# Hand-written orders for the start, the seam and the end of a one-core attention and FFN kernel, a new PSUM layout of the FFN, and v copied by ScalarE

## The chip, the cores and the metric

The kernel runs on 1 core of a Trainium2 chip. The metric is the time of one execution on the device in microseconds (us). An execution has a span (first to last instruction of the profile) and a little time around it.

## The reference

4096 tokens of width 128 (16 sequences of 256) go through one post-layernorm block. The attention is a linear recurrence with gates, for 2 heads of 64:

```python
q, k, v = heads(Wq), heads(Wk), heads(Wv)
k = k / jnp.maximum(jnp.linalg.norm(k, axis=-1, keepdims=True), 1e-12)
gamma = sigmoid(Wg * k + bg); lam = sigmoid(Wl * k + bl); rho = (1.0 - lam) * gamma
# for each token: S = rho * S + (1 - rho) * outer(v, k);  y = einsum('bhv,bhvk->bhk', q, S)
x = layernorm(x + y @ Wo.T)
# fp4_linear(x, w): both rounded in blocks of 16 to the grid 0 .5 1 1.5 2 3 4 6, times the block's max / 6
h = silu(fp4_linear(x, w_gate)) * fp4_linear(x, w_up)
x = layernorm(x + fp4_linear(h, w_down))          # widths 128 -> 352 -> 128
```

All is fp32.

## The kernel before

Five engines run programs of their own and meet only at semaphores; `after(eng, name, count)` is such a wait. Each engine works its program strictly in order, so the order in which the steps are written down for an engine is the schedule.

**Attention** works in 8 groups of 512 tokens (2 sequences). The recurrence is solved in tiles of 128 tokens: running sums of the logarithms of the gates (`cum`, four scans, line 798), the sums centred by their middle value (`mid`, line 804, `cent`, line 826), exponentials of these (`fall`, `grow`, `anchor`), scores v^T q masked by `causal` (`mask`, lines 766 to 768), and products with the transposed `u_sb`. One call of `step(j, ...)` on an engine does the work of several groups: group j's projections and key norm, group j-1's gates, scans and scores, group j-2's products, group j-3's output projection, residual and statistics, group j-4's normalisation. Thus on VectorE (DVE) a step begins with the residual of j-3, then has the scans of j-1 (line 798), a mask, `mid`, the normalisation of j-4 (line 817), `cent`, `kn` (line 832), `yT` (line 839), `wr` (line 849), the copy of v out of PSUM (line 856) and a mask. GpSimd (POOL) adds the two gate logarithms (`log_inv`, line 1020) once the scans are done, then multiplies `wr` by `grow` (line 1026) and by `anchor` (line 1031).

**The FFN** works in 16 pairs of 128-token tiles with `step2(j, ...)`: block maxima, scales and rounding of x for pair j, gate and up products for j-1, the normalisation of h for j-2, its rounding for j-3, transposes for j-4, the down product for j-5, the output norm for j-5 to j-7. DVE's part for one step2 runs from the block maximum of x (line 890) to that of h (line 945). ScalarE (ACT) has the squares that give the rounding step, copies out of PSUM, silu and the output norm; POOL has the final rounding of h (line 1074), the products with the scales (lines 1052, 1058) and the small norms.

**The orders.** `all_steps` (line 231) writes steps 0 to 3, a loop for steps 4 to 7, then the seam: step2(0), step(8), step(9), step(10), step2(1), step(11); `ffn_steps` goes on with step2(2) to step2(7), a loop for 8 to 15 and step2(16) to step2(22). Every engine uses this one order. At step2(16) DVE also has `judge_reach`, some 15 tiny instructions that decide whether a slow fallback path must run (it does not, here).

**The weights** of the FFN are rounded in the shadow of the first steps: maxima and scales on DVE (`weight_scales`), one product on POOL (line 1035, step 0), two integer steps on DVE (`weight_magic`, lines 726, 728, step 1), an addition, a subtraction and a product on POOL (lines 1038, 1041, 1045; steps 1 to 3), each over 1152 columns.

**The loads** are all issued by SyncE (SP) one after another: projection weights, x of group 0, constants, gate columns, x of group 1, and the rest. TensorE (PE) waits for the projection weights, the gate columns and the constants before its first product.

**PSUM** has 8 banks. In the FFN gate uses 0 and 1, the two up buffers 4 and 5, and 2 and 3; the transposes of h 6 and 7; the transposed x bank 6 and the down product bank 7.

Of the kernel before, what the change touches and what calls it, by code (L numbers as in the profile page):

```python
# [36 lines left out]
EXP_BITS = 0x7F800000  # L37
ROUND_GAIN = 1.5 * 2.0 ** 22
# [22 lines left out]
def postln_block(nc, xT_d, x_d, wqkv_d, wo_d, gates_d, wg_d, wu_d, wd_d, const_d, out_d):  # L61
    ctx = ExitStack()
    with ctx:
# [3 lines left out]
        def sem(name):  # L67
# [9 lines left out]
        ones = sb("ones", [P, 1])  # L77
        log_floor = sb("log_floor", [P, 1])
# [7 lines left out]
        w_c = sb("w_c", [P, 9, P])  # L86
# [59 lines left out]
        block_max = sb("block_max", [P, NB])  # L146
# [32 lines left out]
        ps_up = [ps[:, 4:6, 0:FF], ps[:, 2:4, 0:FF]]  # L179
        ps_max = [ps[:, b, FF:FF + NB] for b in (4, 2)]  # L180
        ps_inv = [ps[:, b, FF + NB:FF + 2 * NB] for b in (4, 2)]
        ps_ht = ps[:, 6:8, 0:3 * P]
        ps_xt = ps[:, 6, 0:PT * P]
        ps_dn = ps[:, 7, 0:PT * (P + 2)].rearrange("p (t n) -> p t n", t=PT)

        names = """loaded_w loaded_wo loaded_c loaded_x0 loaded_x1 loaded_xr loaded_xtok loaded_ffn pads setup
            k_proj q_proj v_proj k_summed scored0 scored1 u_turned y_summed o_proj
            q_copied k_squared ss_logged k_rnormed gates_exp gates_logged rho_done fall_done grow_done
# [22 lines left out]
        def cols(buf, p):  # L211
            return buf[:, p, :]
# [18 lines left out]
        def all_steps(eng, step, step2):  # L231

            for j in range(4):
                step(j, j % 2, j // 2)
            with eng.Fori(2, GROUPS // 2) as i:
                step(2 * i, 0, i)
                step(2 * i + 1, 1, i)  # L240
            step2(0, 0, 0)
            step(GROUPS, 0, GROUPS // 2)
            step(GROUPS + 1, 1, GROUPS // 2)
            step(GROUPS + 2, 0, GROUPS // 2 + 1)
            step2(1, 1, 0)
            step(GROUPS + 3, 1, GROUPS // 2 + 1)
            ffn_steps(eng, step2, 2)

        def live(j, lag):
            return not isinstance(j, int) or lag <= j < GROUPS + lag  # L250

        def ffn_steps(eng, step, first=0):


# [885 lines left out]
```

## Time and profile before

| what | value |
|---|---|
| median of 3 runs | 225.99 us (224.22 to 226.78) |
| profiled execution | 226.88 us, span 225.1 us |
| busy: PE / DVE / ACT / POOL | 178.2 / 183.7 / 161.4 / 120.8 us |
| mean granted TensorE clock | 0.933 of 2.4 GHz |

The profiled execution has 1.8 us outside its span. Busy time counts overlapping instructions of an engine once; DVE's instructions overlap their neighbours by some 0.08 us, so that a 512-column one with a duration of 0.68 us costs 0.60 us in a row of them.

### The profile page before, as it was taken

To read this page: it belongs to the slowest core of one execution; us is meant where nothing else is said; L and a number is where in the kernel's file an instruction comes from. 1 tells how busy PE (TensorE), PEld (TensorE's weight loads), DVE (VectorE), ACT (ScalarE), POOL (GpSimd) and SP (SyncE) were. 2 spreads that over 40 slices of the span, in tenths; PEclk is the share of its full clock that TensorE was granted. 3 is DMA by queue.
4 is the path that set the end of the run, shared out by engine and by line. 5 is a ranking of instruction groups with operands and counts; after the bars stand their busy time and mean duration, and the time that the engine had idled before them with its cause. 6 is when DMAs were issued, how large, how long until landed. Compare 5 with 4: busy or idle time off the path is not lost.

```text
span 225.1 us, 3807 instructions
## 1 busy us (share of the span) xinstructions
PE 178.2 (79%) x1019; PEld 122.4 (54%) x1019; DVE 183.7 (82%) x460; ACT 161.4 (72%) x350; POOL 120.8 (54%) x152
## 2 busy tenths in 40 slices
PE   0797799988999995858546799999898989877750
PEld 0133357654656663747323377777676767666640
DVE  0039999999999998983869999999999999999100
ACT  2155869696888876543055578999999999988772
POOL 0004564656527343552031656777878788859941
PEclk9999679999999999785958799999999999999997
DMA  5994000000000000000000000000000000000112
GB/s 178 322 305 118 0 0 4 0 1 3 0 0 0 0 0 1 4 0 0 0 0 0 0 0 6 21 5 24 23 23 23 23 23 23 23 23 25 38 40 55
DMA packets 7332, 7.52 MB, mean 33 GB/s; under 512 B 592, under 2 KB 5904, under 8 KB 7184
## 3 DMA queue, kind: packets, MB, share of 16 engines
q1 hardware_dynamic: 7312, 7.29, 10.7%
q8 instruction: 8, 0.13, 0.2%
q14 instruction: 12, 0.10, 0.1%
HBM read 5.20 MB, written 2.10 MB: 32 GB/s over the span
## 4 chain that ended last, share of the span: by engine, by line
DVE 57%; issue 16%; PE 13%; ACT 7%; DMA 2%; POOL 1%; DVEq 1%; SPq 1%; ACTq 0%; POOLq 0%
DVE cum L798 6%; DVE ps L943 6%; DVE ps L930 5%; DVE a_sb L766 3%; DVE x L817 3%; DVE mid L804 3%; DVE stats L788 2%; DVE x_norm L924 2%; DVE ps L890 2%; DVE ps L945 2%; DVE wr L849 2%; DVE x_sum L934 2%; DVE block_inv L928 2%; PE ps L459 2%; DVE v_sb L856 2%
## 5 line engine op out<-in xcount | busy, mean ns | idle before, releaser
L1074 POOL TENSOR_TENSOR h_round<-h_magic,h_sum 128x704 f32<-128x704 f32 x16 | 26.8, 1677 | 6.9 <-DVE h_sum L912 6.7
L459 PE MATMUL ps<-wdT,hqT 128*128 128x130 f32 (+1 forms) x192 | 27.1, 276 | 2.0 <-ACT hqT L658 2.0
L459 PEld LDWEIGHTS ps<-wdT,hqT 128*128 128x128 f32 (+1 forms) x192 | 25.0, 190 | 5.4 <-ACT hqT L658 2.6
L1052 POOL TENSOR_TENSOR b_q<-x_round,block_scale 128x256 f32<-128x256 f32 x16 | 9.9, 620 | 32.1 <-DVE x_round L937 32.1
L1026 POOL TENSOR_TENSOR u_sb<-wr,grow 128x256 f32<-128x256 f32 x16 | 11.3, 730 | 27.6 <-DVE wr L849 24.7
L486 PE MATMUL ps<-wgT,xqT 128*128 128x352 f32 x64 | 24.4, 508 | 1.4 <-ACT xqT L645 1.4
L490 PE MATMUL ps<-wuT,xqT 128*128 128x352 f32 x64 | 22.6, 478 | 0.7 <-DVE h_sum L912 0.7
L1058 POOL TENSOR_TENSOR b_q<-h_round,block_scale 128x704 f32<-128x704 f32 x16 | 22.2, 1385 | 0.2
L450 PE MATMUL ps<-consts,b_q 128*128 128x128 f32 (+1 forms) x96 | 13.9, 281 | 9.8 <-POOL b_q L1058 8.1
L361 PE MATMUL ps<-xT,wqkv 128*128 128x512 f32 (+1 forms) x16 | 11.5, 811 | 9.4 <-DMA gates<-gate_cols 6.0
L798 DVE TENSOR_TENSOR_SCAN cum<-log_gates 128x128 f32<-128x128 f32 x32 | 17.8, 617 | 0.7 <-ACT log_gates L550 0.4
L490 PEld LDWEIGHTS ps<-wuT,xqT 128*128 128x128 f32 x64 | 13.0, 204 | 8.8 <-issue 1.7
L662 ACT ACTIVATE x_step<-x_norm 128x256 bf16<-128x256 f32 x16 | 6.7, 417 | 15.2 <-DVE x_norm L924 15.2
L450 PEld LDWEIGHTS ps<-consts,b_q 128*128 128x128 f32 (+1 forms) x96 | 10.0, 136 | 13.4 <-POOL b_q L1058 13.4
L943 DVE TENSOR_TENSOR ps<-silu,ps 128x704 f32<-128x704 f32 x16 | 14.2, 890 | 1.7 <-ACT silu L667 1.2
L912 DVE TENSOR_TENSOR h_sum<-h_magic,ps 128x704 f32<-128x704 f32 x16 | 14.1, 879 | 1.9 <-ACT h_magic L634 1.9
L486 PEld LDWEIGHTS ps<-wgT,xqT 128*128 128x128 f32 x64 | 11.9, 207 | 6.2 <-ACT xqT L645 2.3
L930 DVE TENSOR_TENSOR ps<-ps,block_inv 128x704 f32<-128x704 f32 x16 | 14.4, 899 | 0.5
L945 DVE TENSOR_REDUCE ps<-ps 128x44 f32<-128x704 f32 x16 | 14.4, 899 | 0.5
L658 ACT COPY hqT<-ps 128x384 f32<-128x384 f32 x32 | 13.6, 476 | 1.5 <-PE ps L450 1.3
L634 ACT ACTIVATE h_magic<-h_step,step_base 128x704 f32<-128x704 bf16 x16 | 14.1, 882 | 0.5
L624 ACT ACTIVATE y_out<-res,shift,rstd 128x128 f32<-128x128 f32 x32 | 13.9, 484 | 0.6 <-POOL shift L1068 0.6
(136 smaller groups left out, 518.1 us busy)
## 6 DMA issues: line engine op xcount, KB each, us to landing
out<-y_out SPq DMA_DIRECT2D x16, 128.0 KB, 1.8
xT<-x_by_feature SPq DMA_DIRECT2D x1, 1536.0 KB, 7.9
xT<-x_by_feature SPq DMA_DIRECT2D x2, 256.0 KB, 3.5
wqkv<-w_qkv SPq DMA_DIRECT2D x1, 192.0 KB, 2.4
consts<-const SPq DMA_DIRECT2D x1, 192.0 KB, 4.2
w_raw<-w_down SPq DMA_DIRECT2D x1, 176.0 KB, 3.9
w_raw<-w_gate SPq DMA_DIRECT2D x1, 128.0 KB, 3.3
w_raw<-w_up SPq DMA_DIRECT2D x1, 128.0 KB, 3.2
```

The source lines that it names most:

```text
L450: mm = pe.transpose(ps_ht[0:rows, t, c * P:(c + 1) * P], b_q[:, p, t * FF + at:t * FF + at + rows], ident)
L459: pe.matmul(ps_dn[:, t, :], hqT[0:rows, o, t, c, :], wdT[0:rows, c, :], start=(c == 0), stop=False, skip_group_check=True)
L486: mm = pe.matmul(ps_g[:, t, :], xqT[:, o, t, :], wgT[:, :], start=True, stop=True)
L490: mm = pe.matmul(ps_up[o][:, t, :], xqT[:, o, t, :], wuT[:, :], start=True, stop=True)
L634: nc.scalar.activation(h_magic[:, :, :], h_step[:, :, :], ACT.Identity, bias=step_base[:, 0:1]).then_inc(S["h_based"], 1)
L798: last = v.tensor_tensor_scan(cum[:, tile], log_gates[:, 0, tile], log_gates[:, 1, tile], 0.0, ALU.add, ALU.add)
L912: v.tensor_tensor(h_sum[:, :, :], h_magic[:, :, :], ps_up[o], ALU.add).then_inc(S["h_summed"], 1)
L930: v.tensor_tensor(tile_blocks(ps_up[p]), tile_blocks(ps_up[p]), over_tile_blocks(block_inv[:, 0:HB]), ALU.mult).then_inc(S["h_normed"], 1)
L943: v.tensor_tensor(ps_up[o], silu[:, o], ps_up[o], ALU.mult).then_inc(S["hidden"], 1)
L945: v.tensor_reduce(tiles(ps_max[o][:, 0:HB]), tile_blocks(ps_up[o]), AX.X, ALU.max, apply_absolute_value=True).then_inc(S["amaxed"], 1)
L1058: gp.tensor_tensor(blocks(b_q[:, o, 0:HW]), blocks(h_round[:, :]), over_blocks(block_scale[:, o, 0:HB]), ALU.mult).then_inc(S["h_quantised ...
L1074: gp.tensor_tensor(h_round[:, :], h_magic[:, :, :].rearrange("p t f -> p (t f)"), h_sum[:, :, :].rearrange("p t f -> p (t f)"), ALU.subtra ...
```

## The change

Every engine gets an order of its own, written out instruction by instruction, for attention steps 0 to 3, for the seam (from the end of step 7 to FFN step 6), and for the last FFN steps. Between them stand `step(j, p)` for j from 4 to 7 and `step2` for j from 7 to 15.

- **Start.** x of group 0 and of group 1, the up weight and the down weight are issued by ACT instead of SP. PE first runs eight bf16 products of 512 columns on a zeroed tile `warm`, then waits for the projection weights alone. The constants are waited for at the head sums, the gate columns on ACT and DVE.
- **Weights.** The product by the inverse scale moves from POOL to DVE (`norm_w`); the integer steps and POOL's addition and subtraction are replaced by one square on ACT (`square_w`) and two scalar_tensor_tensor on DVE (`sum_w`, `round_w`). POOL keeps the last product (`quantise_w`).
- **Attention step.** v is copied by ACT (`copy_v`). The order within a step changes, and `y_sums` and `o_proj` both belong to group j-3; `scan(j)`, `tail`, `mark`, `middle` and `gaps` of group j stand at the end of DVE's step j. On POOL a step is `grow_u(j-2)`, `root_var(j-4)`, `sum_logs(j-1)`.
- **Seam.** The remaining attention work of groups 4 to 7 and the first six FFN pairs are interleaved. `mean_w` reads the copied down weight in SBUF. The transposes of x for pairs 0 and 1 go to banks 4 and 6.
- **FFN.** The up buffers are banks 4, 5 and 6, 7; the transposes of h use banks 2 and 3, shared with the transposed x (bank 2) and the down product (bank 3). Semaphores are split (`gated`/`upped`, `x_amaxed`/`h_amaxed`, `h_turned1`/`h_turned0`).
- **End.** The rounding and the scaling of pair 15's h are done by DVE; `judge_reach` comes after them, `count_far` after the last down product.

```diff
-            sp.dma_start(xT[:, 0, :], xT_d[:, 0:GW]).then_inc(S["loaded_x0"], 16)
-            pe.wait_ge(S["loaded_w"], 32)
-            pe.wait_ge(S["loaded_c"], 16)
+            pe.wait_ge(S["warm"], 1)
+            for _ in range(8):
+                pe.matmul(ps[:, 3, :], warm[:, 0:P], warm[:, :], start=True, stop=True)
+            pe.wait_ge(S["loaded_w"], 16)
...
+            act.dma_start(xT[:, 0, :], xT_d[:, 0:GW]).then_inc(S["loaded_x0"], 16)
+            act.dma_start(w_raw[:, 3:5, :], wu_d[0:2 * P, :].rearrange("(c p) k -> p c k", p=P)).then_inc(S["loaded_ffn"], 16)
+            act.wait_ge(S["pads"], 1)
+            act.dma_start(w_raw[:, 6:9, :].rearrange("p c k -> p (c k)")[:, 0:FF], wd_d).then_inc(S["loaded_ffn"], 16)
+            act.dma_start(xT[:, 1, :], xT_d[:, GW:2 * GW]).then_inc(S["loaded_x1"], 16)
...
+            def step(j, p):              # PE
+                y_sums(j - 3, o)
+                k_proj(j, p)
+                scores(j - 2, p, 0)
+                o_proj(j - 3, o)
+                scores(j - 1, o, 1)
+                sum_squares(j, p)
+                turn_u(j - 2, p)
+                v_proj(j, p)
+                q_proj(j, p)
...
+            def step(j, p):              # ACT
+                exp_rho(j - 2, p)
+                exp_grow(j - 2, p)
+                exp_anchor(j - 2, p)
+                exp_lam(j - 1, o)
+                square_k(j, p)
+                log_decay(j - 1, o)
+                cross(j - 2, p, 0)
+                cross(j - 1, o, 1)
+                log_ss(j, p)
+                copy_u(j - 2, p)
+                root_k(j, p)
+                exp_fall(j - 2, p)
+                copy_v(j, p)
+                copy_q(j, p)
+                exp_gam(j, p)
...
+            def step(j, p):              # DVE
+                statistics(j - 3, o)
+                after(dve, "stat_done", j - 2)
+                norm_k(j, p)
+                aggregate(j - 3, o)
+                centre(j - 1, o)
+                norm_x1(j - 4, p)
+                fall_y(j - 2, p)
+                write(j - 1, o)
+                mask(j - 1, o, 0)
+                residual(j - 2, p)
+                mask(j, p, 1)
+                scan(j, p)
+                tail(j, p)
+                mark(j, p)
+                middle(j, p)
+                gaps(j, p)
...
+            max_w()                      # DVE, steps 0 and 1 of the explicit start
+            norm_k(0, 0)
+            pad_w()
+            invert_w()
+            norm_w()
+            scan(0, 0)
+            mark(0, 0)
+            middle(0, 0)
+            tail(0, 0)
+            mask(0, 0, 1)
+            centre(0, 0)
+            mask(0, 0, 0)
+            norm_k(1, 1)
+            gaps(0, 0)
+            write(0, 0)
+            mask(1, 1, 1)
+            sum_w()
+            round_w()
+            norm_k(2, 0)
+            scan(1, 1)
...
+            square_k(0, 0)               # ACT, explicit start
+            log_ss(0, 0)
+            root_k(0, 0)
+            copy_v(0, 0)
+            exp_gam(0, 0)
+            exp_lam(0, 0)
+            copy_q(0, 0)
+            log_decay(0, 0)
+            square_k(1, 1)
+            square_w()
...
+            sum_logs(0, 0)               # POOL, explicit start
+            grow_u(0, 0)
+            quantise_w()
+            sum_logs(1, 1)
...
+            pad(16, 0)                   # DVE, end
+            invert_h(14, 0)
+            scale(16, 0)
+            sum_h(13, 1)
+            norm_h(14, 0)
+            product(15, 1)
+            max_h(15, 1)
+            sum_h(14, 0)
+            pad(17, 1)
+            invert_h(15, 1)
+            scale(17, 1)
+            norm_h(15, 1)
+            sum_h(15, 1)
+            round_h(15, 1)
+            quantise_h(15, 1)
+            judge_reach()
+            tell_far()
```

## Rows read from the trace of the kernel before

**Rows 1.** A stretch: PE, PEld, DVE, ACT, POOL busy, PEclk, DMA, GB/s.

```profile
70.00:84.00 14.00, 13.89 (x104) 9.26 (x103) 13.93 (x45) 12.14 (x23) 6.74 (x8) 1.00 0.00 0
```

**Rows 2.** The chain that ended last, in order of time, from the first product.

```profile
6.04 2.09 PE ps L361 x2
...
11.00 0.70 ACT ss_log L558
...
18.93 3.08 DVE cum L798 x4
```

**Rows 3.** ACT by line: Ln of the gates, one exponential, copy of q.

```profile
L550 ACT ACTIVATE log_gates<-e_gates,ones 128x1024 f32<-128x1024 f32 x8 | 9.1, 1138 | 0.0
...
L598 ACT ACTIVATE e_gates<-kn,gates 128x512 f32<-128x512 f32 x8 | 6.4, 802 | 0.0
...
L589 ACT COPY q_sb<-ps 128x512 f32<-128x512 f32 x8 | 4.6, 580 | 1.4 <-PE ps L395 1.4
```

**Rows 4.** DMA issues: size and median time to landing in us.

```profile
xT<-x_by_feature SPq DMA_DIRECT2D x2, 256.0 KB, 3.5
```

**Rows 5.** Engines by time, steps 3 and 4: scans beside weight steps.

```profile
38.98 2.63 POOL L1041 TENSOR_TENSOR w_raw<-w_t,w_c 128x1152 f32<-128x1152 f32 x1
...
39.86 2.97 DVE L798 TENSOR_TENSOR_SCAN cum<-log_gates 128x128 f32<-128x128 f32 x4
...
50.18 2.50 DVE L798 TENSOR_TENSOR_SCAN cum<-log_gates 128x128 f32<-128x128 f32 x4
```

**Rows 6.** DVE by line: all scans.

```profile
L798 DVE TENSOR_TENSOR_SCAN cum<-log_gates 128x128 f32<-128x128 f32 x32 | 17.8, 617 | 0.7 <-ACT log_gates L550 0.4
```

**Rows 7.** All engines by time, steps 5 and 6.

```profile
60.70 1.37 DVE L798 TENSOR_TENSOR_SCAN cum<-log_gates 128x128 f32<-128x128 f32 x4
...
62.23 1.27 POOL L1020 TENSOR_TENSOR log_inv<-log_gates 128x512 f32<-128x512 f32 x1 [0.66 <-DVE cum L798]
...
62.57 0.97 DVE L804 TENSOR_SCALAR mid<-cum 128x4 f32<-128x4 f32 x1
...
67.28 0.68 DVE L856 COPY v_sb<-ps 128x512 f32<-128x512 f32 x1
67.58 1.42 POOL L1026 TENSOR_TENSOR u_sb<-wr,grow 128x256 f32<-128x256 f32 x2 [4.08 <-DVE wr L849]
...
69.08 0.63 POOL L1031 TENSOR_TENSOR u_sb<-u_sb,anchor 128x256 f32<-128x256 f32 x1
...
70.10 1.37 DVE L798 TENSOR_TENSOR_SCAN cum<-log_gates 128x128 f32<-128x128 f32 x4
```

**Rows 8.** PE by time: two successive v projections, PE busy throughout between them.

```profile
35.03 1.13 PE L416 MATMUL ps<-xT,wqkv 128*128 128x512 f32 x2
...
44.04 1.12 PE L416 MATMUL ps<-xT,wqkv 128*128 128x512 f32 x2
```

**Rows 9.** DVE's busy time and PEclk, last scan's end to step 7.

```profile
93.10:146.75 53.65, 45.59 (x123) 0.82 0.01 4
```

**Rows 10.** DVE by time in the seam, the idle time before it in brackets.

```profile
105.52 0.69 DVE L839 SCALAR_TENSOR_TENSOR yT<-ps,fall 128x512 f32<-128x512 f32 x1 [3.11 <-PE ps L409]
```

**Rows 11.** The chain that ended last: FFN loop, and DVE in step 16.

```profile
149.15 0.90 DVE ps L930
...
155.01 0.90 DVE ps L930
...
199.13 0.43 DVE spans L737
...
201.39 0.89 DVE h_sum L912
```

**Rows 12.** All engines by time, from the last rounding of h to the end.

```profile
209.99 0.89 DVE L912 TENSOR_TENSOR h_sum<-h_magic,ps 128x704 f32<-128x704 f32 x1 [1.87 <-ACT h_magic L634]
...
212.85 1.38 POOL L1058 TENSOR_TENSOR b_q<-h_round,block_scale 128x704 f32<-128x704 f32 x1
...
220.82 0.88 ACT L624 ACTIVATE y_out<-res,shift,rstd 128x128 f32<-128x128 f32 x2 [0.58 <-POOL shift L1068]
```

More of the change, by code:

```diff
@@ L659, in step2 @@
                 if live2(j, 0):
[L660 to L662 removed]
+                    square_x(j, p)
                 if live2(j, 1):
[L664 to L667 removed]
@@ new lines, in _ @@
+            scan(0, 0)
[13 more added lines that the diff above has]
+            scan(1, 1)
+            middle(1, 1)
+            tail(1, 1)
+            fall_y(0, 0)
+            centre(1, 1)
+            mask(1, 1, 0)
@@ new lines, in _ @@
+            gaps(1, 1)
+            write(1, 1)
+            residual(0, 0)
+            mask(2, 0, 1)
+            mark(1, 1)
+            scan(2, 0)
+            tail(2, 0)
+            middle(2, 0)
+            gaps(2, 0)
+            mark(2, 0)
+            statistics(0, 0)
+            norm_k(3, 1)
+            aggregate(0, 0)
+            centre(2, 0)
+            fall_y(1, 1)
+            write(2, 0)
+            mask(2, 0, 0)
+            residual(1, 1)
+            mask(3, 1, 1)
+            scan(3, 1)
@@ new lines, in _ @@
+            tail(3, 1)
+            mark(3, 1)
+            middle(3, 1)
+            gaps(3, 1)
+            for j in range(4, GROUPS):
+                step(j, j % 2)
+            max_x(0, 0)
+            centre(7, 1)
+            pad(0, 0)
+            max_x(1, 1)
+            invert_x(0, 0)
+            pad(1, 1)
+            scale(0, 0)
+            norm_x(0, 0)
+            mask(7, 1, 0)
+            sum_x(0, 0)
+            invert_x(1, 1)
+            round_x(0, 0)
+            norm_x(1, 1)
@@ new lines, in _ @@
+            scale(1, 1)
+            fall_y(6, 0)
+            statistics(5, 1)
+            sum_x(1, 1)
+            norm_x1(4, 0)
+            round_x(1, 1)
+            aggregate(5, 1)
+            residual(6, 0)
+            write(7, 1)
+            statistics(6, 0)
+            product(0, 0)
+            aggregate(6, 0)
+            max_h(0, 0)
+            mean_w()
+            product(1, 1)
+            max_x(2, 0)
+            norm_x1(5, 1)
+            pad(2, 0)
+            max_h(1, 1)
@@ new lines, in step2 @@
+                if live2(j, 5):
+                    root_out(j - 5, o)
+                if live2(j, 2) and not late(j - 2):
+                    round_h(j - 2, p)
+            sum_logs(0, 0)
+            grow_u(0, 0)
+            quantise_w()
+            sum_logs(1, 1)
+            grow_u(1, 1)
+            sum_logs(2, 0)
+            for j in range(4, GROUPS):
+                step(j, j % 2)
+            grow_u(6, 0)
+            root_var(4, 0)
+            quantise_x(0, 0)
+            sum_logs(7, 1)
```

1421 lines of the change are left out of this document (892 added, 529 removed).

## The prediction

> **What bounds the kernel now.** I read the busy table by stretch first. In the attention loop DVE is busy 13.93 of 14 us and PE 13.89 at the high clock, ACT only 12.14 [rows 1]. So two engines are nearly full there. DVE sets the pace: a step takes 9.40 us from scan to scan [rows 7]. But PE's own work for a step is 9.01 us, seen where it had nothing to wait for [rows 8]. Whatever DVE sheds, a step can shrink by 0.4 us only. Second, DVE's busy table for the seam, 93.1 us (end of the last scans) to 146.75 (start of FFN step 7): 45.59 of 53.65 us busy, so 8.06 idle [rows 9]; the timeline shows gaps such as one of 3.11 us behind PE [rows 10], while PE's granted clock averages 0.82, a mix of its two levels (1.2 and 2.4 GHz) [rows 9]. Third, the chain in FFN steps: the same DVE line comes back after 5.86 us [rows 11], DVE being on the chain throughout. Fourth, the chain at both ends: 18.93 us pass before the first scans, and they last until 22.01 [rows 2]; from the last sum of h at 209.99 to 225.1 there are 15.1 us [rows 12]. Idle time of DVE at the start, in the seam and at the end is what an order can win.
>
> **Start, to the end of group 0's scans.** Before, 22.01 us. The first product starts at 6.04, released by the last of four queued loads; now it needs the projection weights (first on SP, and the smaller) and x (first on ACT's queue), 3.5 us from issue to landing [rows 4]; issued within 0.8 to 1.2 us, x lands by 4.3 to 4.7. I take 4.7. The chain to the end of the log (11.70) is 5.66 us and stays [rows 2]. After it come an exponential (0.73, the span of two such links less the gap), the product with k (0.68, priced as the 512-column DVE row), two exponentials at 0.80, the copy of q at 0.58 and the Ln at 1.14 [rows 3, 7]: 4.7 us, 10.4 in all. The three projections that used to stand between (11.74 to some 17.2) are off the path. Two of its products took 2.09 us at the low clock where the same shape takes 1.13 at the high one [rows 2, 8]; if the eight products on `warm` lift the clock, 1.9 come off: 8.5. The scans take 1.37 instead of 3.08, since POOL's weight product no longer runs beside them [rows 2, 7]. 4.7 + 8.5 + 1.4 = 14.6, a gain of 7.4 us, or 5.5 with a cold PE.
>
> No row has a bf16 product. Eight of them cost nothing if they end before x lands; at the fp32 price of 2.09 us each they would hold PE until 17.8, 13 us late. I take them as hidden: fp32 runs as two recorded pieces a product [rows 2], bf16 must be less, and the wait for x covers 3.6 us. The Trainium skill ("TensorE: Matmul & The Clock Gate", section "Wait — 56ns, not 53.3ns?") gives 427 ns each when cold; by it they would take an estimated 3.4 us.
>
> **Groups 1 to 3.** Before, from 22.01 to the end of group 3's scans at 52.68 (50.18 + 2.50 [rows 5]), 30.7 us. The scans' total is 17.8 us where eight times 1.37 is 11.0, so 6.9 us were spent waiting [rows 6, 7]. Where it went the timeline shows: a scan that starts at 39.86 beside a POOL weight instruction ends 1.2 us after that one does (41.61) [rows 5]. 1.7 of the 6.9 is counted above; 5.2 fall here. They go, because POOL's weight work shrinks to one product; that one (2.2 us by its sister's length, less 0.7 of head start) still stands beside group 1's scans: +1.5. Three v copies leave DVE: -1.8. Three 1152-column DVE passes replace two integer ones: +1.5 (between 0.9 and 2.0). On the other side the early start finds the pipeline empty: Ln of group 1 waits behind the copy of the transposed u of group 0, so scans 0 and 1 are a latency chain of about 13 us instead of 10. I charge 2.6 for it. Sum -1.4, ends -5 (no such wait) and +1.
>
> **Steps 4 to 7.** The v copy frees 0.60 us of DVE a step (0.68 less overlap) [rows 7] and costs ACT 0.50 to 0.58 (the q copy's price [rows 3]); ACT rises from 12.14/14 of 9.4 = 8.15 to 8.7 us, under DVE's. Against it stands the new place of two instructions. `mid` works on 4 columns yet takes 0.97 us: it ends at 63.54 where POOL's `log_inv` ends at 63.50 [rows 7]. Before, a mask of 0.6 us ran in that shadow. Now `middle` comes 0.2 us after the scans, right when `sum_logs` starts: it waits 1.2 us instead of 0.8, +0.4. `grow_u` starts 0.2 us behind `write` and lasts with its second product until 2.3 us behind it (67.58 to 69.71) [rows 7]; now only two masks and the residual (1.8 us) lie between `write` and the scans, so the scans wait some 0.3 us, +0.3. And `residual` and `mask(j, 1)` follow PE's `o_proj` and `scores` closely; +0.2 to +0.4. Sum: -0.6 + 0.4 + 0.3 + 0.1 = about +0.1 at half of the last, so 9.5 us a step; ends 9.0 (PE's floor) and 10.0 (all waits in full). Four steps: +0.4, ends -1.6 and +2.4.
>
> The Trainium skill ("GPSIMD Engine Reference", section "Specifications") says that POOL shares its SBUF interfaces with VectorE, and that this bites DVE instructions in a two-port mode or with two SBUF inputs. The trace agrees: `mid` is of the first sort, the scans of the second. The rule speaks against the change's new order, and is a rival below.
>
> **Seam, 93.1 to 146.75.** Before step 7 DVE had already done FFN pair 0's rounding, 2.8 us, which now falls into the seam; so scans end 2.8 earlier and the seam is 2.8 longer: nothing in sum. DVE's other work is the same (+0.4 for `middle`). Of 8.06 us idle I keep 2.5: gaps like that behind PE [rows 10] are filled, since `fall_y(7)` now has two products and two maxima of h ahead of it, and silu of pair 0 comes 6 us of DVE work after its rounding. What is late next is PE: from the last q projection to pair 5's up product it has some 37 us of work at the high clock (three times y, scores and output projection at 9.0 a group less the projections, six gate and up pairs, three sets of transposes, two down products) in 51 us. -5.2, ends -7.5 and 0.
>
> **FFN steps 7 to 15** keep their DVE instructions, order and lengths; banks are only renamed, with the same sharing (x transposed with half of h, down with the other half). 0, ends -2 and +2.
>
> **End.** At step 16 `judge_reach` held up the sum of pair 13 by 2.2 us (199.13 to 201.39 [rows 11]) and with it PE's last up product; the product of silu and up then also waits for silu, so 1.4 of it come back. The last rounding and scaling took POOL from 210.9 to 214.23 [rows 12]; on DVE two passes of 0.89 [rows 12] take 1.9: -1.4. ACT's order in the last steps holds this back or helps by 1. -2.8, ends -5 and -0.5. `judge_reach` now lies beside the copies and the down product of pair 15, which last 8 us: nothing.
>
> **Sum** against the profiled execution: -7.4 - 1.4 + 0.4 - 5.2 + 0 - 2.8 = -16.4; span 225.1 to 208.7, time 226.88 to 210.5. The median shown is 0.9 lower than that execution: 209.6 us.
>
> **Rivals.** (1) PE's floor paces the attention: waits for POOL fall into PE's shadow, steps take 9.0 (-2.0 against 9.5), groups 1 to 3 gain 1 more, the seam keeps 1 us idle: 205. For it: 13.89 of 14 busy [rows 1]. Chance 0.17. (2) The clock stays low: with pauses at the start PE is cold through group 0 (+1.9), and in the seam, where 37 us of work in 51 leave pauses, half of it at the low level adds up to 18 us of PE of which DVE sees some 4: 215.5. For it: 0.82 over the old seam [rows 9]; against it, 1.00 where PE is busy [rows 1]. Chance 0.18. (3) The shared interface bites in full, 10.0 a step and +1.5 in groups 1 to 3: 213. Chance 0.13. (4) The hand-written seam does not do what it says: an engine stands at an instruction written too early, and idle remains as it was (+5.6) with a cold start (+1.9): 217. With it I count the `warm` products at the fp32 price (222). Chance 0.07. (5) Slower than before: in every attention step POOL's `grow_u` pair falls fully on the scans (2.1), `log_inv` on `middle` (1.2), and each of `centre` and `write`, which read two SBUF tiles, on another POOL instruction of 1.3; the step is then 8.0 + 0.5 + 2.1 + 1.2 + 2.6 = 14.4. Over seven steps, against 9.5, +34: 244. It decides from 11.8 a step on. Against it: POOL is busy only 6.74 of 14 us [rows 1], so they can't all collide. Chance 0.03. The forecast itself (206.5 to 212.5) keeps 0.42.
>
> **Range.** 8 in 10: from 203.5, which leaves out the best ends together, to 217, which leaves out (5) and half of (4). Two executions of this kernel differ by 1%, and less than that can't be told from no change. Faster by over 1% (under 223.7): all but (5) and a tail: 0.94; within 1%: 0.03; slower: 0.03.
>
> **What the profile after would show.** First product at 4.3 to 5 us, with 1.1 rather than 2.1 us; first scans ended by 14 to 16; DVE scans of group 3 ended by 44, of group 7 by 80 to 83; steps of 9.0 to 10.0; `middle` still near 1.2 us; scans over 1.37; DVE idle in the seam under 4 us; FFN steps of 5.8 to 5.9; 22 to 23 us from the last max of h in the loop to the end. The prediction is wrong above all if the seam's PE clock falls, or if a wait that I took for covered paces the attention steps.

## The result, and the profile after

| | before | after |
|---|---|---|
| median | 225.62 us (224.22 to 226.78) | 208.31 us (208.17 to 208.78) |
| after / before | | 0.924, 95% interval 0.918 to 0.930 |
| span of the profiled execution | 225.1 us | 206.4 us |
| mean granted TensorE clock | 0.933 | 0.975 |

The forecast was 209.6 us (span 208.7). Its stages came out within 1.1 us, except for one: the seam gave 4.3 us more than I had written down.

The page of the changed kernel, DVE's busy tenths and the clock in 40 slices of 5.2 us, and the group of the scans:

```profile
DVE  1386898899999999999959999999999999977620
...
PEclk9999999999999999999759999999999999999996
...
L1132 DVE TENSOR_TENSOR_SCAN cum<-log_gates 128x128 f32<-128x128 f32 x32 | 12.1, 438 | 1.7 <-ACT log_gates L698 1.7
```

Between the start and the last FFN steps DVE falls under 8 tenths in one slice only, the 21st, and there the clock has its dip. All scans take 12.1 us where they took 17.8 [rows 6].

**Start.** Engines by time:

```profile
1.20 3.60 PE L331 MATMUL ps<-warm 128*128 128x512 bf16 x8 [1.20 <-DVE warm L1024]
...
4.65 1.30 PE L341 MATMUL ps<-xT,wqkv 128*128 128x512 f32 x2
...
8.52 1.35 DVE L1046 TENSOR_REDUCE w_pad<-w_raw 128x72 f32<-128x1152 f32 x1 [2.44 <-DMA w_raw<-w_up]
...
9.79 0.68 DVE L1118 SCALAR_TENSOR_TENSOR kn<-k_rn,ps 128x512 f32<-128x512 f32 x1
...
13.63 1.37 DVE L1132 TENSOR_TENSOR_SCAN cum<-log_gates 128x128 f32<-128x128 f32 x4 [0.80 <-ACT log_gates L698]
```

The eight `warm` products end at 4.80, 0.15 us after the first fp32 product was sent; group 0's scans end at 15.00, where they had ended at 22.01 [rows 2]. Between them stands `max_w`, which waits for the up weight and holds `kn` back until 9.79.

**Group 1's scans** beside the one weight product left on POOL:

```profile
24.18 2.16 POOL L1605 TENSOR_TENSOR w_q<-w_raw,w_scale 128x1152 f32<-128x1152 f32 x1 [2.69 <-DVE w_raw L1069]
...
25.26 2.31 DVE L1132 TENSOR_TENSOR_SCAN cum<-log_gates 128x128 f32<-128x128 f32 x4 [0.45 <-ACT log_gates L698]
```

0.94 us over the 1.37 that they need, the same pattern as in [rows 5]. Group 3's scans end at 43.36.

**A step of the attention**, groups 5 and 6:

```profile
61.16 1.36 DVE L1132 TENSOR_TENSOR_SCAN cum<-log_gates 128x128 f32<-128x128 f32 x4
...
62.69 1.31 POOL L1581 TENSOR_TENSOR log_inv<-log_gates 128x512 f32<-128x512 f32 x1
62.71 0.16 DVE L1138 TENSOR_SCALAR mid<-cum 128x4 f32<-128x4 f32 x1
62.78 1.24 DVE L1153 TENSOR_TENSOR gap<-gap_tail,cum 128x2 f32<-128x2 f32 x1
...
63.94 0.86 DVE L1196 BATCH_NORM_STATS2 stats<-res 128x6 f32<-128x128 f32 x4
...
70.74 1.36 DVE L1132 TENSOR_TENSOR_SCAN cum<-log_gates 128x128 f32<-128x128 f32 x4
```

9.58 us from scans to scans, 9.40 before [rows 7]. `mid` slips in ahead of `log_inv` and takes 0.16 us instead of 0.97; the next instruction, `gap`, has two columns to work on and stands for 1.24 us, until `log_inv` ends.

**Seam.** The stretch from the last scans (81.66) to FFN step 7 (128.64), columns PE, PEld, DVE, ACT, POOL busy, clock; then PE and DVE by time where DVE waits:

```profile
81.66:128.64 46.98, 35.92 (x207) 25.41 (x207) 44.12 (x133) 28.17 (x61) 25.07 (x30) 0.93 0.01 4
```

```profile
98.49 1.16 PE L405 MATMUL ps<-wo,yT 128*128 128x128 f32 x8 [1.33 <-DVE yT L1178]
101.72 0.69 PE L442 MATMUL ps<-consts,b_q 128*128 128x128 f32 x2 [2.07 <-POOL b_q L1611]
102.87 2.71 PE L453 MATMUL ps<-wgT,xqT 128*128 128x352 f32 x4 [0.46 <-ACT xqT L765]
105.38 2.38 PE L465 MATMUL ps<-wuT,xqT 128*128 128x352 f32 x4
...
107.87 0.90 DVE L1264 TENSOR_TENSOR ps<-silu,ps 128x704 f32<-128x704 f32 x1 [2.52 <-PE ps L465]
```

2.86 us idle, 8.06 before [rows 9]. After pauses of 1.33 and 2.07 us PE ran at its lower level (1.2 GHz): the gate products took 2.71 us, and the silu product waited 2.52 us for the up products. Everywhere else in the seam the clock is at 2.4 GHz, and the same four products take 1.35 to 1.45.

**FFN steps.** Nine steps from 128.64 to 182.2: 5.95 us each. In the kernel before, the same nine took 5.83 each (one of its loop steps, 5.86: [rows 11]). One step by time:

```profile
154.76 0.42 DVE L1275 RECIPROCAL block_inv<-ps 128x44 f32<-128x44 f32 x1
155.22 0.90 DVE L1281 TENSOR_TENSOR ps<-ps,block_inv 128x704 f32<-128x704 f32 x1
156.03 0.42 DVE L1252 SCALAR_TENSOR_TENSOR x_sum<-x_step,x_norm 128x256 f32<-128x256 bf16 x1
...
156.82 0.89 DVE L1264 TENSOR_TENSOR ps<-silu,ps 128x704 f32<-128x704 f32 x1
157.75 0.90 DVE L1268 TENSOR_REDUCE ps<-ps 128x44 f32<-128x704 f32 x1
158.55 0.42 DVE L1217 TENSOR_REDUCE ps<-x 128x16 f32 x1
```

An instruction that needs the one just before it starts after that one's end (157.75 behind 156.82 + 0.89); one that doesn't starts before it (158.55 behind 157.75 + 0.90). The difference is 0.12 us.

**End.** The silu product of pair 15, then the last pair's sum and scaling:

```profile
186.04 0.90 DVE L1264 TENSOR_TENSOR ps<-silu,ps 128x704 f32<-128x704 f32 x1 [1.48 <-ACT silu L770]
...
192.60 0.89 DVE L1287 TENSOR_TENSOR h_sum<-h_magic,ps 128x704 f32<-128x704 f32 x1 [2.35 <-ACT h_magic L780]
...
194.45 0.89 DVE L1300 TENSOR_TENSOR b_q<-h_round,block_scale 128x704 f32<-128x704 f32 x1
```

From the sum's start to the span's end: 13.8 us, 15.1 before [rows 12].

### The profile page after: what moved, and what is told of

Read it like the earlier page. It is cut to its first block, busy times and chain, and to the rows that moved or that the text cites. A ratio compares the mean times of both kernels' runs of the same rounds, so it can differ in the third digit from the quotient of the medians.

```text
span 206.4 us, 3869 instructions
## 1 busy us (share of the span) xinstructions
PE 168.7 (82%) x1027; PEld 116.5 (56%) x1027; DVE 175.3 (85%) x456; ACT 164.9 (80%) x359; POOL 112.2 (54%) x147
## 4 chain that ended last, share of the span: by engine, by line
DVE 39%; issue 20%; PE 19%; ACT 12%; DMA 3%; POOL 2%; SPq 1%; DVEq 1%; ACTq 0%; POOLq 0%
DVE ps L1264 5%; PE ps L496 4%; DVE ps L1268 3%; PE ps L465 3%; DVE x L1209 3%; DVE x_sum L1252 3%; PE ps L453 3%; DMA w_raw<-w_up 3%; DVE cum L1132 3%; DVE stats L1196 2%; PE ps L405 2%; DVE a_sb L1170 2%; DVE ps L1217 2%; ACT k_rn L672 2%; DVE block_inv L1275 2%
## 5 line engine op out<-in xcount | busy, mean ns | idle before, releaser
L1617 POOL TENSOR_TENSOR h_round<-h_magic,h_sum 128x704 f32<-128x704 f32 x15 | 25.2, 1680 | 5.0 <-DVE h_sum L1287 3.8
L453 PE MATMUL ps<-wgT,xqT 128*128 128x352 f32 x64 | 23.4, 489 | 2.6 <-ACT xqT L765 2.6
L1624 POOL TENSOR_TENSOR b_q<-h_round,block_scale 128x704 f32<-128x704 f32 x15 | 20.8, 1387 | 0.4
L1581 POOL TENSOR_TENSOR log_inv<-log_gates 128x512 f32<-128x512 f32 x8 | 10.3, 1293 | 18.1 <-DVE cum L1132 18.1
L770 ACT ACTIVATE silu<-ps 128x704 f32<-128x704 f32 x16 | 12.1, 754 | 6.1 <-PE ps L453 5.9
L465 PEld LDWEIGHTS ps<-wuT,xqT 128*128 128x128 f32 x64 | 12.5, 199 | 7.5 <-issue 1.8
L453 PEld LDWEIGHTS ps<-wgT,xqT 128*128 128x128 f32 x64 | 11.4, 198 | 7.6 <-ACT xqT L765 4.0
L1268 DVE TENSOR_REDUCE ps<-ps 128x44 f32<-128x704 f32 x16 | 14.3, 892 | 0.3
L810 ACT ACTIVATE y_out<-res,shift,rstd 128x128 f32<-128x128 f32 x32 | 13.9, 485 | 0.6 <-POOL shift L1634 0.6
L474 PE MATMUL ps<-consts,b_q 128*128 128x128 f32 (+1 forms) x48 | 8.4, 284 | 6.4 <-POOL b_q L1624 5.5
L1132 DVE TENSOR_TENSOR_SCAN cum<-log_gates 128x128 f32<-128x128 f32 x32 | 12.1, 438 | 1.7 <-ACT log_gates L698 1.7
L775 ACT ACTIVATE h_step<-ps 128x704 bf16<-128x704 f32 x16 | 12.0, 748 | 1.6 <-DVE ps L1281 1.6
```

The lines of the kernel that those rows point to most:

```text
L453: mm = pe.matmul(ps_g[:, t, :], xqT[:, p, t, :], wgT[:, :], start=True, stop=True)
L465: mm = pe.matmul(ps_up[p][:, t, :], xqT[:, p, t, :], wuT[:, :], start=True, stop=True)
L810: last = nc.scalar.activation(y_out[:, p, t, :], res2[:, p, t, 0:P], ACT.Identity, scale=rstd2[:, p, t:t + 1], bias=shift2[:, p, t:t + 1])
L1132: last = v.tensor_tensor_scan(cum[:, tile], log_gates[:, 0, tile], log_gates[:, 1, tile], 0.0, ALU.add, ALU.add)
L1268: v.tensor_reduce(tiles(ps_max[p][:, 0:HB]), tile_blocks(ps_up[p]), AX.X, ALU.max, apply_absolute_value=True).then_inc(S["h_amaxed"], 1)
L1617: gp.tensor_tensor(h_round[:, :], h_magic[:, :, :].rearrange("p t f -> p (t f)"), h_sum[:, :, :].rearrange("p t f -> p (t f)"), ALU.subtra ...
```

## The experiments

Each kernel is the changed kernel with one edit. It was timed against the kernel before on the same chip, so ratios compare best; the changed kernel itself has 0.9239 and, in a second series, 0.9235. "Against after" below is the difference of the ratio from 0.9237, times 226.3 us; the interval of a ratio is about ±0.004 (±0.9 us), and the 0.9237 has one of its own, so that I estimate ±1.2 us for a difference: one below that is not told from none.

| run | edit | median us | ratio | against after |
|---|---|---|---|---|
| e9_same | none | 208.78 | 0.9235 | 0 |
| e1_no_warm | no `warm` products | 209.35 | 0.9243 | +0.1 |
| e4_loads_sp | loads on SP | 210.65 | 0.9285 | +1.1 |
| e3_v_on_dve | v copy on DVE | 212.02 | 0.9351 | +2.6 |
| e2_gaps_late | `gaps` after `centre` | 205.71 | 0.9090 | -3.3 |
| e5_filler | spare products in the seam | 206.36 | 0.9133 | -2.4 |
| e11_products_late | `fall_y(7)` first | 212.99 | 0.9407 | +3.8 |
| e6_ffn_order | FFN order, many swaps | 215.96 | 0.9578 | +7.7 |
| e12_invert_first | FFN order, one swap | 206.75 | 0.9123 | -2.6 |
| e7_round_pool | last rounding on POOL | 210.36 | 0.9330 | +2.1 |
| e8_drain_order | other order at the end | 211.42 | 0.9354 | +2.6 |
| e10_gaps_filler | e2 and e5 together | 203.76 | 0.8999 | -5.4 |

### The start

```diff
             pe.wait_ge(S["warm"], 1)
-            for _ in range(8):
-                pe.matmul(ps[:, 3, :], warm[:, 0:P], warm[:, :], start=True, stop=True)
```

> The changed kernel without the eight bf16 products on `warm`. My theory: the products end at 4.8 us, as x lands, and cost nothing; they only lift TensorE's clock. Without them the first fp32 products run at the low level (2.1 instead of 1.1 us), two of them are on the chain to the first scans, group 0's scans end at 16.9 instead of 15.0, and most of that 1.9 us stays to the end: 210 us. Rival: the pauses of group 0's chain (PE waits for squares, logs and exponentials) let the clock fall anyway, or the time is absorbed in groups 1 to 3, where VectorE has work in store: within 0.5 us of the changed kernel.

```profile
4.38 2.04 PE L339 MATMUL ps<-xT,wqkv 128*128 128x512 f32 x2 [4.38 <-DMA xT<-x_by_feature]
...
14.68 1.37 DVE L1130 TENSOR_TENSOR_SCAN cum<-log_gates 128x128 f32<-128x128 f32 x4 [0.80 <-ACT log_gates L696]
```

Without the `warm` products the first two fp32 products take 2.04 us each. With them the second takes 1.10 in all twelve profiled executions, but the first is not sure to be fast: 1.30 us in the first profile of the changed kernel, 1.92 in that of e9_same, from 1.02 to 2.04 in the twelve. (The granted clock reads 1.00 over this stretch in every run, also where a product takes 2.04 us; here the level is read off the durations.) And the scans come only 1.05 us later than in the first profile of the changed kernel (0.4 to 0.8 later than in the other runs that leave the loads alone, which begin them at 13.9 to 14.3), because `max_w` had held `kn` until 9.79 and part of the delay falls into that wait; and without the `warm` products the first one starts 0.27 us earlier. Of the 1.9 us that I had put on the clock, the time shows 0.1, which is no difference that can be told.

```diff
-            act.dma_start(xT[:, 0, :], ...)      # and w_up, w_down, x of group 1
+            sp.dma_start(xT[:, 0, :], ...)       # all on SP, in the old order
```

> The changed kernel with all loads issued by SP in the order of the kernel before (x of group 0 second). My theory: the first product starts 0.7 us later than its 4.65 us, because its two loads queue behind each other and a third follows; the up and down weights land 1 to 2 us later, which delays `max_w` and with it `norm_k` of group 0, which stands behind it on VectorE. Together +1.5 us (0.7 to 3): 209.8. Rival: the start is bound by the landing time of a single load and the queue does not matter: within 0.3 us.

```profile
4.45 1.02 PE L345 MATMUL ps<-xT,wqkv 128*128 128x512 f32 x2
...
10.13 1.35 DVE L1045 TENSOR_REDUCE w_pad<-w_raw 128x72 f32<-128x1152 f32 x1 [3.96 <-DMA w_raw<-w_down]
11.40 0.68 DVE L1117 SCALAR_TENSOR_TENSOR kn<-k_rn,ps 128x512 f32<-128x512 f32 x1
```

The times say +1.1, which by itself is not quite told from none (its runs go from 208.35 to 213.60 us); the trace has the first scans 1.0 to 1.6 us later than in the runs that leave the loads alone (15.24). So the size is about as expected, but my reason was half wrong. The first product is not later at all (4.45). The split of the loads pays through the weights: they are the last loads, `max_w` waits for them until 10.13, and `kn` stands behind it, 1.6 us later than in the first profile of the changed kernel.

### The attention step

```diff
-                copy_v(j, p)          # ACT, groups 4 to 7
...
                 norm_x1(j - 4, p)
+                copy_v(j, p)          # DVE
                 fall_y(j - 2, p)
```

> The changed kernel with the v copy of groups 4 to 7 back on VectorE, between `norm_x1` and `fall_y`. My theory, VectorE paces the steps: +0.6 us a step, 9.58 to 10.2, so +2.4 us: 210.7. Rival 1, TensorE's 9.0 us pace them: less than +0.5 us. Rival 2, ScalarE sheds 0.55 us a step and its exponentials come earlier, which gives back part of it: +1 us.

```profile
58.71 0.68 DVE L1177 COPY v_sb<-ps 128x512 f32<-128x512 f32 x1
...
68.88 0.68 DVE L1177 COPY v_sb<-ps 128x512 f32<-128x512 f32 x1
```

10.17 us a step, +0.59, for an instruction that costs 0.60 in a row of them. (The last step, which passes into the seam, takes 10.89 instead of 9.38, and the seam after it is 1.1 shorter.) DVE paces these steps; PE has 0.6 us of slack in them and ACT more.

```diff
                 middle(j, p)
-                gaps(j, p)
...
                 centre(j - 1, o)
+                gaps(j - 1, o)
```

> The changed kernel with `gaps` (a 2-column VectorE instruction that reads two SBUF operands and stands for 1.24 us while GpSimd's `log_inv` runs) moved behind `centre` of the next step, for groups 2 to 7. Theory A (the stall belongs to the instruction): the statistics, one SBUF operand each, run in GpSimd's shadow, VectorE sheds 1.1 us a step, and PE's own 9.0 us become the floor: steps of 9.0 to 9.1 instead of 9.58, groups 2 and 3 also 0.5 to 1 shorter, in all -3 us: 205.5. Theory B (GpSimd holds VectorE's access whatever comes next): `statistics` takes 1.9 instead of 0.86 us, steps stay at 9.58: 208.3. Theory C: the scans then wait for TensorE or ScalarE as before, since a step is bound elsewhere: 208.3 with idle time on VectorE instead of a stall.

DVE and POOL by time, then the busy time of a stretch of the loop (PE first, DVE third):

```profile
60.30 1.36 DVE L1132 TENSOR_TENSOR_SCAN cum<-log_gates 128x128 f32<-128x128 f32 x4
...
61.83 1.31 POOL L1581 TENSOR_TENSOR log_inv<-log_gates 128x512 f32<-128x512 f32 x1 [0.62 <-DVE cum L1132]
61.85 0.16 DVE L1138 TENSOR_SCALAR mid<-cum 128x4 f32<-128x4 f32 x1
61.92 0.86 DVE L1196 BATCH_NORM_STATS2 stats<-res 128x6 f32<-128x128 f32 x4
...
64.35 0.16 DVE L1153 TENSOR_TENSOR gap<-gap_tail,cum 128x2 f32<-128x2 f32 x1
...
69.31 1.04 DVE L1132 TENSOR_TENSOR_SCAN cum<-log_gates 128x128 f32<-128x128 f32 x3
```

```profile
60.00:74.00 14.00, 14.00 (x100) 9.05 (x100) 13.15 (x49) 13.12 (x26) 6.97 (x9) 1.00 0.01 2
```

Theory A, to the number. The statistics run their 0.86 us in full beside `log_inv`, `gap` takes 0.16, and a step takes 9.01 us: PE busy 14.00 of 14 us. So the wait is the instruction's and not DVE's: with POOL at work, what waits is what reads two operands from SBUF (or is a `mid` with one, which was caught in the kernel before). And PE's 9.0 us [rows 8] is the floor that I had named. The Trainium skill ("GPSIMD Engine Reference", section "Specifications") has the same two classes, two SBUF inputs or a 2-port mode; the traces agree, `gap` 1.24 against 0.16, and the statistics, which have one SBUF input, unchanged.

### The seam

```diff
             y_sums(7, 1)
+            filler(4)    # matmul(ps[:, 0, 352:512], wqkv[:, 1, :], xT[:, 0, 0:160])
             o_proj(7, 1)
+            filler(6)
```

> The changed kernel with ten more fp32 products of 160 columns on TensorE in the seam, four ahead of group 7's output projection and six behind it, where TensorE stood idle for 1.33 and 2.07 us; their result goes to unused columns of bank 0 and nobody reads it. My theory: those pauses are what took the clock to its low level at 102.9 us, so the gate and up products of pair 2 take 1.4 us instead of 2.71 and 2.38, and the 2.5 us that `product(2)` waited on VectorE go: 206 us. Rival: the clock falls all the same or the fillers delay the output projection: 208.3 or more, up to +1.

```profile
103.90 1.45 PE L453 MATMUL ps<-wgT,xqT 128*128 128x352 f32 x4 [0.49 <-ACT xqT L772]
105.19 1.35 PE L465 MATMUL ps<-wuT,xqT 128*128 128x352 f32 x4
```

The gate and up products are back at 1.45 and 1.35 us and DVE's wait of 2.52 is gone, -2.4 us. From 100 to 108 us the granted clock is 1.00, where it was 0.57. The pauses did it. A run of the unaltered kernel shows that they are a matter of chance too:

> The changed kernel again, unaltered, as the measure for the runs beside it. Theory and rival alike: 208.3 us, and the profile shows by how much the start (landing of the first loads) and the seam differ from one execution to the next: up to 0.7 us at the first scans, more in the seam if TensorE's clock falls at another pause.

```profile
82.67 1.22 PE L367 MATMUL ps<-q_sb,v_sb 64*128 64x256 f32 x4 [1.05 <-ACT a_sb L734]
```

Here the clock also fell at the first pause of the seam (0.58 up to 90 us, 1.00 in the first profile, where the same scores took 0.70 us), and FFN step 7 began at 130.84 instead of 128.64. The run with the spare products has that early dip as well and yet begins step 7 at 127.43.

> The changed kernel with both edits that helped: `gaps` behind `centre` for groups 2 to 7, and the ten spare products in TensorE's pauses of the seam. If the two gains are independent they add: -2.6 and -2: 203.8 us. Rival: the shorter attention steps leave TensorE without slack, the seam begins with more pauses, the clock falls there at a place without spare products, and only one of the two gains is left: 205.7.

```profile
79.60:124.08 44.48, 36.52 (x227) 26.81 (x227) 44.12 (x133) 28.11 (x61) 25.06 (x30) 1.00 0.01 4
```

The gains add within the noise (-3.3, -2.4, together -5.4). Clock 1.00 through the whole seam, DVE idle 0.36 us of 44.48. The first pause of the seam (1.05 us) has no spare products and did not cost the clock in this execution; in e5_filler's and e9_same's it did. At 203.76 us this kernel is the fastest measured here, 0.900 of the kernel before (0.896 to 0.904).

```diff
             statistics(6, 0)
-            product(0, 0)
             aggregate(6, 0)
-            max_h(0, 0)
             mean_w()
-            product(1, 1)
-            max_x(2, 0)
             norm_x1(5, 1)
+            fall_y(7, 1)
+            product(0, 0)
+            max_h(0, 0)
+            product(1, 1)
+            max_x(2, 0)
             pad(2, 0)
             max_h(1, 1)
             invert_h(0, 0)
             invert_x(2, 0)
-            fall_y(7, 1)
```

> The changed kernel with `fall_y` of group 7 ahead of the products and maxima of h of pairs 0 and 1 in VectorE's seam, instead of behind them. My theory for the seam (idle time was won by putting FFN work ahead of `fall_y(7)`): VectorE waits some 3 us for TensorE's sums of group 7, as it did in the kernel before (3.11), and the pause for `product(2)` shrinks by at most 0.5 because the output projection starts a little earlier: +2 us, 210.3. Rival: the 2.5 us that `product(2)` waits today absorb it: within 0.5 us.

```profile
98.57 0.69 DVE L1178 SCALAR_TENSOR_TENSOR yT<-ps,fall 128x512 f32<-128x512 f32 x1 [2.60 <-PE ps L396]
...
112.16 0.90 DVE L1264 TENSOR_TENSOR ps<-silu,ps 128x704 f32<-128x704 f32 x1 [1.67 <-PE ps L465]
```

The idle time of [rows 10] is back (2.60, 3.11 before), and the later wait gives only 0.85 of it back. FFN work ahead of `fall_y(7)` is what filled it. The times say +3.8. The trace has as much: the seam takes 50.85 us (82.09 to 132.94) where it took 46.98, 2.7 of it DVE's idle time and 1.2 its busy time (45.28 for 44.12), with the same instructions. Of the 1.2, 0.7 are two that GpSimd's products now hold: a two-column one of `mean_w` 0.56 instead of 0.17 us, `norm_x1` 1.41 instead of 1.10. (The profile of e9_same is only 2.2 us shorter than this one, but it has the early dip of the clock, and this one has not.)

### The FFN steps

```diff
-  max_x  pad  sum_h  invert_x  scale  norm_x  invert_h  norm_h  sum_x  round_x  product  max_h
+  max_x  sum_h  pad  scale  invert_x  invert_h  norm_x  norm_h  sum_x  product  round_x  max_h
```

> The changed kernel with VectorE's order in FFN steps 7 to 15 changed so that fewer instructions stand right behind the one whose result they need (`sum_h` behind `max_x`, `invert_h` behind `invert_x`, `norm_h` behind `norm_x`, `product` behind `sum_x`, `round_x` behind `product`). In the trace a dependent neighbour starts 0.12 us later than an independent one (`max_h` 0.93 us after the start of `product`, where `product` starts 0.81 after that of its independent neighbour). My theory: three or four such pairs a step go, VectorE sheds 0.3 to 0.4 us of 5.87, ScalarE with 5.53 us of work becomes the floor: -2.5 to -3 us over nine steps: 205.6. Rival: ScalarE or the chain through GpSimd and TensorE already paces these steps, or `round_x`, now 0.9 us later, makes the gate product late: 208.3 or slower by 1 to 2.

POOL and DVE by time:

```profile
157.43 1.67 POOL L1619 TENSOR_TENSOR h_round<-h_magic,h_sum 128x704 f32<-128x704 f32 x1
```

```profile
158.18 1.21 DVE L1252 SCALAR_TENSOR_TENSOR x_sum<-x_step,x_norm 128x256 f32<-128x256 bf16 x1
159.68 0.90 DVE L1264 TENSOR_TENSOR ps<-silu,ps 128x704 f32<-128x704 f32 x1 [0.30 <-PE ps L465]
```

A miss of 10 us. A step takes 6.67 us, not 5.5; the nine give 6.1 us of the 7.7, and 1.3 more come behind them. `x_sum` reads two SBUF operands; in the old order it starts just as POOL's `h_round` ends (156.03, `h_round` from 154.39 for 1.68), now it stands inside it, 1.21 instead of 0.42 us. And `round_x`, 0.9 us later, makes x of the next pair late, so that the silu product waits for PE. I had priced the second and not seen the first, though it is the rule of the attention step.

```diff
+  ... scale  invert_h  norm_x  norm_h ...
-  ... scale  norm_x  invert_h  norm_h ...
```

> The changed kernel with `invert_h` ahead of `norm_x` in FFN steps 7 to 15, so that `norm_h` no longer stands right behind the reciprocal that it needs. A dependent neighbour costs 0.12 us in the trace (0.46 instead of 0.34 from `invert_h` to `norm_h`). My theory: 0.12 us a step over nine steps, -1.1 us: 207.2. Rival 1: `norm_x` now feeds ScalarE's square 0.34 us later, `x_sum` waits, nothing is won: 208.3. Rival 2: something slides under GpSimd's `h_round`: +0.8 us a step: 215.

```profile
159.58 0.42 DVE L1275 RECIPROCAL block_inv<-ps 128x44 f32<-128x44 f32 x1
...
160.19 0.89 DVE L1281 TENSOR_TENSOR ps<-ps,block_inv 128x704 f32<-128x704 f32 x1
```

The reciprocal, `x_norm` and the way to `norm_h` take 0.61 us now; in the old order it is 0.34 for `x_norm` and then 0.46. In the later steps two take 11.47 us instead of 11.77, 0.15 a step; in the first three it is 0.33 each, and the nine together take 51.7 us instead of 53.6. The span is only 1.3 below the first profile of the changed kernel, because this execution came to step 7 0.5 us later. The ratio says -2.6, which agrees with the -1.9 of the trace; it is more than the 0.12 a step that I had worked out, and I don't know why the first three give more. The Trainium skill ("VectorE: DVE Perf Modes", section "The DRAIN you can't avoid") says of a row of eight copies that the semaphore after each costs nothing extra. Here an instruction that waits for its neighbour and one that doesn't differ by 0.12 us, and the measurement decides.

### The end

```diff
-            round_h(15, 1)      # DVE
-            quantise_h(15, 1)
...
             root_out(12, 0)     # POOL
+            round_h(15, 1)
+            quantise_h(15, 1)
             root_out(13, 1)
```

> The changed kernel with the rounding and scaling of pair 15 on GpSimd again. My theory: GpSimd takes 1.68 + 1.39 us where VectorE takes 1.8, all of it on the chain that ends last: +1.4 us: 209.7. Rival: the last chain is also held by ScalarE's copies and output norms of pairs 13 and 14, so it shows less than +0.5.

```profile
193.17 1.67 POOL L1615 TENSOR_TENSOR h_round<-h_magic,h_sum 128x704 f32<-128x704 f32 x1 [0.50 <-DVE h_sum L1287]
194.92 1.39 POOL L1622 TENSOR_TENSOR b_q<-h_round,block_scale 128x704 f32<-128x704 f32 x1
```

PE by time, the start of pair 15's down product:

```profile
197.91 1.21 PE L496 MATMUL ps<-wdT,hqT 128*128 128x130 f32 x6 [0.68 <-ACT hqT L786]
```

The sum starts at 192.20, the scaling ends at 196.31: 4.11 us, where DVE needs 2.74 (192.60 to 195.34). That is the 1.4 of the forecast, of which 1.1 reaches pair 15's down product. The rest of the +2.1 is the clock: PE had paused for 1.22 and 0.68 us, the granted clock from 197.9 to 201.3 is 0.58, and that down product with its residual takes 3.36 us; in the changed kernel it takes 2.06 at 1.00. So this run prices the rounding at 1.1 to 1.4, and the fall of the clock behind a longer pause at 1.3.

```diff
             gate(15, 1)                 # PE
+            up(15, 1)
             turn_h0(12, 0)
             turn_h1(12, 0)
-            up(15, 1)
...
+            silu_gate(15, 1)            # ACT
             norm_out(10, 0, 5)
             copy_h0(12, 0)
             copy_h1(12, 0)
-            silu_gate(15, 1)
...
+            square_h(15, 1)
+            base_h(15, 1)
             norm_out(11, 1, 5)
-            square_h(15, 1)
             copy_res(13, 1)
-            base_h(15, 1)
```

> The changed kernel with another order at the end: up product of pair 15 ahead of the transposes of pair 12, silu of pair 15 ahead of the output norm of pair 10, square and base of pair 15 ahead of the output norm of pair 11 and the copy of pair 13. My theory: `product(15)` starts 0.6 us earlier and the chain from `norm_h(15)` to `sum_h(15)` loses 0.6 us in which ScalarE did other work: -1.2 us: 207.1. Rival: what is moved behind (copies of transposed h, sums of squares) then ends last: 208.3.

```profile
195.30 0.52 PE L474 MATMUL ps<-consts,b_q 128*128 128x128 f32 x3 [1.14 <-ACT res L796]
```

Slower, by 2.6. The last chain's own waits became shorter (silu product after 0.87 instead of 1.48 us, last sum after 2.03 instead of 2.35), but the work moved behind them ends last: from the maximum of pair 14 to the last sum of h it is 10.5 us, 10.4 in the changed kernel, and from the end of the scaling to the end of the span 12.7 instead of 11.1. The line above has the reason: PE's transposes of pair 14's h stand 1.14 us for `copy_res(13)`, which the edit put behind `base_h(15)` and `norm_out(11)`; in the changed kernel they have no such wait. Pair 14's down product comes after them, and pair 15's after that. The rival was right, and the drain hangs on more than one chain. (1.2 us of this profile's extra time lie ahead of the end, where nothing was edited.)

## Why the prediction was right

Stage by stage, in the profiled executions; the second column is the step's own sum, put on the rows of before:

| stage | predicted | found |
|---|---|---|
| start to end of group 0's scans | -7.4 | -7.0 (22.01 to 15.00) |
| groups 1 to 3 | -1.4 | -2.3 (30.67 to 28.36) |
| steps 4 to 7, without FFN pair 0's rounding (2.8) | +0.4 | +0.7 (40.42 - 2.8 to 38.30) |
| seam, with that rounding | -5.2 | -9.5 (53.65 + 2.8 to 46.98) |
| FFN steps 7 to 15 | 0 | +1.1 (52.5 to 53.6) |
| end | -2.8 | -1.7 (25.9 to 24.2) |
| sum | -16.4 | -18.7 |

**Start.** Right in its sum (in the other executions of this start the scans end at 15.3 to 15.7, a gain of 6.3 to 6.7). Its working took the clock for 1.9 us of it; e1_no_warm puts that at about nothing in the time and at most 1.05 in the trace. Two things were wrong in it: `kn` waited for `max_w`, which I had not put on the path, and the first of the two products can still run at the low level behind the `warm` ones (up to 2.04 us). That the sum came out is in part luck. The new order of the projections and the earlier first product should give the rest; no run takes them out one by one. The eight `warm` products took 3.60 us and were hidden but for 0.27 us at most (in e5_filler they took 3.36, and the first product starts at 4.40, as without them).

**Groups 1 to 3.** The stall in [rows 5] went as worked out: one weight product on POOL left, costing 0.94 where I had charged 1.5. That, and 12.6 us from the end of scans 0 to the end of scans 1 where I had taken 13, makes the 0.9 us difference.

**Steps 4 to 7.** 9.58 us against 9.5 (the terms of my sum, -0.6 + 0.4 + 0.3 + 0.1, give +0.2 and not +0.1, so 9.6). `middle` was not the one to wait, `gaps` was; the charge of 1.2 us a step was right in size and wrong in name. I had read the rule off `mid` and the scans and had not asked of each instruction that follows `sum_logs` how many SBUF operands it has. `grow_u` held up no scan: it ends 0.1 us behind their start, and they take 1.36. The waits for PE came at the upper end, 0.2 us each before `residual` and `mask`. That DVE paces and that PE's floor is 9.0 are both shown (e3, e2). Of the forecast's rivals, (1) needed DVE's stall to be hidden, and it was not; e2 shows what it would have been worth.

**Seam.** Here a term was mis-sized. Idle time went from 8.06 to 2.86 us as forecast (2.5), at the right place: e11 gives back the idle time of [rows 10]. What I had wrong is DVE's busy time, "the same", so 45.59 + 2.8 + 0.4 = 48.8 us; it was 44.12. 1.2 of the 4.7 is `mid` (0.97 and my 0.4 of charge, less 0.16), 0.8 are a mask that now comes before the last scans end, and `mark`, 0.38 before and 0.16 now; against that stands 0.9 for the statistics of one more group. The remaining 3.6 has no row of its own. By the sums of the durations (53.2 us before, 54.9 after) and the busy times, DVE's instructions overlap by 10.8 us now and by 7.6 before: in the hand-written order fewer stand right behind the one they need (some of the 3.2 is the overlap within the rounding that moved in). e12 shows that cost at 0.15 to 0.33 us for one such pair a step, in the FFN loop, and e11 shows that another order of the same instructions in the seam changes DVE's busy time by 1.2 us; that it explains the whole 3.6 is argued from this, not shown. Rival (2), the clock, was half right: 2.5 us of DVE's waits are the clock's (e5), at a mean of 0.93, and in another execution 2.2 more.

**FFN steps.** 0.12 us a step over before. 0.3 of the sum lies in the first one, where `h_sum` starts 0.2 us late and the profile names nothing that it waits for (ACT had ended `h_magic` at 128.66). The rest is not settled; in every second step `pad`, which now waits for two semaphores, starts 0.55 instead of 0.45 us behind `max_x`.

**End.** The rounding on DVE gave nearly its 1.4 (15.1 to 13.8 us behind the last sum's start; 1.1 to 1.4 by e7). Of the 1.4 for `judge_reach` 0.4 came (10.8 to 10.4 us from the end of the loop to the last sum): the silu product, which had waited 0.23 us, now waited 1.48, for ACT's silu. ACT came to that only at 185.25, behind the output norm of pair 10 and two copies, and ended it at 186.01; the up product had ended at 185.83. Shortening that wait alone won nothing (e8). I had written of ACT's order "holds this back or helps by 1" and counted nothing.

For rivals (3) to (5) the traces have nothing: of POOL's instructions in a loop step only `log_inv` falls on one of DVE's that must wait, the seam's idle time went, and the `warm` products took a fraction of the fp32 price.

## What to carry to other kernels

Where GpSimd works beside VectorE, list for each of its instructions which VectorE instruction is next in line, and put one there with a single SBUF operand or with PSUM operands; moving one two-column instruction here is worth 3.3 us of 209. In a hand-written order, put independent instructions between a result and its reader, but check each swap against the first rule: the order with all the swaps cost 7.7 us, where one of them alone won 1.9 us in the trace and 2.6 in the times. Where TensorE must pause ahead of products that others wait for, spare products into unused PSUM columns are worth a try.

## What the runs showed of the hardware

- A VectorE instruction with two SBUF operands that is due while a GpSimd instruction runs waits until that one has ended, whatever its own size: two columns 1.24 us instead of 0.16, sixteen 1.44 instead of 0.18 (`judge_reach` in e7), 256 columns 1.21 instead of 0.42. Statistics of one SBUF operand, and products with a PSUM operand, run at full speed beside it.
- GpSimd's power of four columns (1.05 us, from 61.65 in the changed kernel) ran beside scans and held up none of them (1.36 us). The other way round, its power of two columns took 1.34 us instead of 0.70 where VectorE's last scaling, with two SBUF operands, ran beside it (194.56).
- TensorE's clock fell to its lower level after pauses of 1 to 2 us in the seam and at the end (e7), in one execution at a place where in another it stayed up, and with two of the pauses filled it stayed at 1.00 through the seam (e10).
- Eight bf16 products of 512 columns took 3.60 us at the start, 0.43 each once under way. The first fp32 product after them took from 1.02 to 2.04 us, from one execution to another, and the second 1.10 in all; without them the first two took 2.04 each. The granted clock reads 1.00 there in both cases.
